# Expert 0's input columns built by TensorE from rows gathered ahead and one-hot products, with the sums of squares moved to other engines

## The diff under test

Expert 0's transposed input (`xT`, 8 pieces of 128 x 512 columns) no longer comes wholly from a gather after the last choice. Rows of the first 12 tiles that expert 0 takes are gathered as soon as their list is known (`gather_early`; a slot that is still empty reads a row of zeros). PE turns them into PSUM with products by the identity (`early_columns`), and adds the rows of the last batch, which are still in SBUF, with one-hot products (`late_rows`); ScalarE, and VectorE has a like helper, copies the pieces out. Only the fifth slot tile is still gathered late. The groups of the choice are now four (8, 4, 2, 2). The sum of squares of w1[0] and w2[0] is the diagonal of a product of their upper 16 bits with themselves on PE (`gram`). The second normalisation's statistics come from the accumulator of the residual add (the sum) and from a Square of the centred row on ScalarE (`square_rows`), in place of bn_stats. Several scalings move between GpSimd, VectorE and ScalarE, the first context matrix waits for the identity only and no longer for all constants, the buffers are laid out anew, and the order of the front's work is new on every engine. In the loop the four loads of the next w1 wait also for 0, 1, 3 and 7 tiles of the current expert's first product, and one load of w2 comes ahead of the last of them. At the loop's start ScalarE also waits for the last store of rows before it writes w2's halves over them.

```diff
-GROUPS = ((0, 8), (8, 12), (12, 16))
+GROUPS = ((0, 8), (8, 12), (12, 14), (14, 16))
+W1_TILES = (0, 1, 3, 7)
...
+        gram_ps = marks_ps[:, P:2 * P]
+        sums_ps = marks_ps[:, 2 * P:2 * P + 1]
+        grams = [gram_ps, mm2[1][:, P:2 * P]]
+        sums_of = [sums_ps, mm2[1][:, 2 * P:2 * P + 1]]
+        early_slots = cut(64, 8, F16).rearrange("p (s c) -> p s c", s=FULL)
+        late_banks = [mm2[0], mm2[1], mm1[1][:, 0, :], mm1[1][:, 1, :], spare_ps, mm1[0][:, 1, :], mm2[0], mm2[1]]
+        late_order = [h * KD + k for k in range(KD) for h in range(2)]
+        on_diagonal = small[:, 7 * P:8 * P]
...
+            def load_w1_part(e, k, after):
+                sp.wait_ge(q["w1_lo"], after * KD + k + 1)
+                if W1_TILES[k] > 0:
+                    alone(sp, q["sp_passed"])
+                    sp.wait_ge(q["mm1_done"], after * NF + W1_TILES[k])
+                sp.dma_start(w1_stage[:, k, :], w1_t[e, :, k, :]).then_inc(w1_in[k], 16)
...
+            def gather_early():
+                pool.wait_ge(q["no_row_in"], 16)
+                pool.wait_ge(q["prod_done"], NT)
+                pool.wait_ge(q["split_out"], 32 * (B - 1))
+                pool.wait_ge(q["early_ready"], 1)
+                alone(pool, q["pool_passed"])
+                for s in range(FULL):
+                    pool.indirect_dma_start(
+                        early_slots[:, s, :], None, xsplit[0:EARLY * P + 1, :],
+                        bass.IndirectOffsetOnAxis(ap=row_early[:, s:s + 1], axis=0)).then_inc(x_got[s], 16)
...
+            def gram(j, k):
+                pe.wait_ge((w1_in, w2_in)[j][k], 16)
+                if j == 1:
+                    pe.wait_ge(q["prod_read"], NT)
+                data = (w1_stage[:, k, :], w2_stage[:, WF * k:WF * (k + 1), :].rearrange("p f d -> p (f d)"))[j]
+                tops = data.bitcast(BF16).rearrange("p (c t) -> p c t", t=2)[:, :, 1]
+                for c in range(NF):
+                    piece = tops[:, c * P:(c + 1) * P]
+                    mm = pe.matmul(grams[j], piece, piece, start=(k == 0 and c == 0), stop=(k == KD - 1 and c == NF - 1),
+                                   skip_group_check=True)
+                mm.then_inc(q["grammed"], 1)
...
-            def turn_slots(s, into):
-                pe.wait_ge(x_got[s], 16)
-                if s >= 2:
-                    pe.wait_ge(xT_in[s - 2], 16)
-                for j in range(2 * KD):
-                    mm = pe.transpose(into[:, j, :], x_slots[:, s, j * P:(j + 1) * P], ident16[:, :])
-                mm.then_inc(q["turned_slots"], 1)
...
+            def early_columns(c):
+                for s in range(FULL):
+                    pe.wait_ge(x_got[s], 16)
+                if c == 0:
+                    pe.wait_ge(q["prod_read"], NT)
+                elif c == 1:
+                    pe.wait_ge(q["sums_read"], 2)
+                elif c < 4:
+                    pe.wait_ge(q["xnT_ready"], NT)
+                elif c == 4:
+                    pe.wait_ge(q["logits_read"], 2)
+                    pe.wait_ge(q["c_kept"], B)
+                elif c == 5:
+                    pe.wait_ge(q["logits_read"], len(GROUPS))
+                else:
+                    pe.wait_ge(xT_in[0], 16)
+                j = late_order[c]
+                for s in range(FULL):
+                    pe.matmul(late_banks[c][:, s * P:(s + 1) * P], early_slots[:, s, j * P:(j + 1) * P], ident16[:, :],
+                              start=(s == 0), stop=False, skip_group_check=True)
+            def late_rows(c, m0, m1):
+                pe.wait_ge(split_ready[B - 1], 2)
+                h, k = late_order[c] // KD, late_order[c] % KD
+                for m in range(m0, m1):
+                    pe.wait_ge(q["onehot_ready"], EARLY + m + 1)
+                    mm = pe.matmul(late_banks[c][:, :], xn_split[:, m, h, k * P:(k + 1) * P], first_onehot(EARLY + m)[:, 0:WIDE],
+                                   start=False, stop=(m == MT - 1), skip_group_check=True)
+                if m1 == MT:
+                    mm.then_inc(q["late_done"], 1)
...
+            gram(1, 0)
+            gram(1, 1)
+            gram(1, 2)
+            place(2)
+            gram(1, 3)
             turn_norm(3, [3])
-            place(0)
-            router(3, [0])
-            router(3, [1])
-            place(1)
             router(3, [2])
+            sums(1)
...
+            late_rows(0, 0, MT)
+            late_rows(1, 0, MT)
+            late_rows(2, 0, MT)
...
+            early_columns(7)
+            late_rows(7, 0, MT)
+            find_rows(13, 16)
             find_gates()
...
-            def square(j, k):
-                act.wait_ge((w1_in, w2_in)[j][k], 16)
-                need(act, q["squared"], j * KD + k)
-                data = (w1_stage[:, k, :], w2_stage[:, WF * k:WF * (k + 1), :].rearrange("p f d -> p (f d)"))[j]
-                nc.scalar.activation(unread, data, ACT.Square, accum_out=squares[:, j, k:k + 1]).then_inc(q["squared"], 1)
...
+            def square_rows(i):
+                act.wait_ge(q["mean2"], norm_of(i) + 1)
+                need(act, q["row_squared"], i - 1)
+                nc.scalar.activation(unread[:, i % 2, :], x_all[:, i, :], ACT.Square, bias=neg_mean[:, i:i + 1],
+                                     accum_out=row_square[:, i:i + 1]).then_inc(q["row_squared"], 1)
...
-            def first_columns(s):
-                act.wait_ge(q["turned_slots"], s + 1)
-                nc.scalar.activation(xT[:, :, s * P:(s + 1) * P], xT_banks[s % 2][:, :, :],
-                                     ACT.Copy).then_inc(xT_in[s], 16)
+            def late_columns(c):
+                columns_wait(act, c)
+                nc.scalar.activation(xT[:, late_order[c], 0:WIDE], late_banks[c][:, :], ACT.Copy).then_inc(xT_in[c // 2], 8)
...
-                                           ALU.mult, ALU.add).then_inc(q["prod_read"], 1)
-                    dve.wait_ge(q["prod_read"], b * MT + m + 1)
-                    alone(dve, q["rows_new"])
-                    last = V.bn_stats(bn2[:, b % 2, m, :], x_tile(b, m))
-                prep.step(last)
...
+            def early_rows():
+                dve.wait_ge(q["found_done"], EARLY)
+                V.tensor_copy(row_early[:, :], found_ps[:, 0:FULL, 0]).then_inc(q["early_ready"], 1)
+            def late_columns(c):
+                columns_wait(dve, c)
+                V.tensor_copy(xT[:, late_order[c], 0:WIDE], late_banks[c][:, :]).then_inc(xT_in[c // 2], 8)
...
+            choose(2)
+            low_w1(0, 1)
+            first_places(2)
             low_rows(3, 0)
+            first_norm(1)
             low_rows(3, 1)
-            first_places(1)
-            first_onehots(8, 12)
-            choose(2)
-            powers()
...
+            choose(3)
+            first_places(3)
+            first_onehots(14, 16)
             low_w1(0, 2)
             low_w1(0, 3)
-            first_norm(1)
```

More of the change, by code:

```diff
@@ L374, in _ @@
             with nc.sync.Fori(0, E - 1) as e:
-                load_w1(e + 1, e * KD)
-                load_w2(e + 1, e * NF)
+                load_w1_part(e + 1, 0, e)
+                load_w1_part(e + 1, 1, e)
+                load_w1_part(e + 1, 2, e)
+                load_w2_part(e + 1, 0, e)
+                load_w1_part(e + 1, 3, e)
+                for k in range(1, KD):
+                    load_w2_part(e + 1, k, e)
                 turn_slots(e + 1)
@@ L417, in context_down, with rows_up, rows_down, low_rows @@
                 by_blocks(b, c_deq[:, b, :]).then_inc(c_ready[b], 1)
-            def rows_down(b, h):
-                pool.wait_ge(q["x_rounded"], 2 * b + h + 1)
+            def rows_up(b, h):
+                pool.wait_ge(q["x_up_ready"], b + 1)
                 half = xq[b % 2][:, 2 * h * D:(2 * h + 2) * D].rearrange("p (j n) -> p j n", n=P)
[L422 to L428, removed]
+                scales = x_up[:, b, 2 * h * KD:(2 * h + 2) * KD].unsqueeze(2).broadcast_to([P, 2 * KD, P])
+                nc.gpsimd.tensor_tensor(half, half, scales, ALU.mult).then_inc(x_upped[b], 1)
+            def rows_down(b, ms):
+                for m in ms:
+                    pool.wait_ge(q["x_rounded"], 2 * b + m // 2 + 1)
+                    tile = xq[b % 2][:, m * D:(m + 1) * D].rearrange("p (j n) -> p j n", n=P)
+                    scales = x_deq[:, b, m * KD:(m + 1) * KD].unsqueeze(2).broadcast_to([P, KD, P])
+                    nc.gpsimd.tensor_tensor(tile, tile, scales, ALU.mult).then_inc(xq_ready[b], 1)
+            def low_rows(b, h):
+                half = slice(2 * h, 2 * h + 2)
+                pool.wait_ge(q["xn_hi"], 2 * b + h + 1)
+                nc.gpsimd.tensor_tensor(xn_split[:, half, 1, :], xn[:, half, :], xn_split[:, half, 0, :],
+                                        ALU.subtract).then_inc(split_ready[b], 1)
+            rows_up(0, 0)
+            rows_up(0, 1)
+            rows_down(0, range(MT))
             context_up(1)
-            context_down(0)
```

(102 more changed lines are left out.)

486 lines of the change are left out of this document (229 added, 257 removed).

## What the kernel has to compute

```python
# first stage, per batch
x = x + tanh(g_xattn) * (quant_1x128(layernorm(x)) @ quant_128x128(ctx).T)     # 512x512 by 512x512

# second stage, all S = 2048 rows together
xr     = layernorm(x)                                   # S x 512
probs  = softmax(xr @ Wg)                               # S x 8
gate_vals, expert_idx = top_k(probs, 2)
pos    = place of the row in its expert's list, in row order; kept = pos < C     # C = 640
dispatched = xr[rows of expert e]                       # 640 x 512
h          = relu(dispatched @ w1[e])                   # 640 x 2048
expert_out = h @ w2[e]                                  # 640 x 512
x = x + tanh(g_ffn) * (gate-weighted sum of each row's two expert outputs)
```

## The kernel as it stood

| what | value |
|---|---|
| time, median of 3 runs | 877.54 us (877.23 to 878.75) |
| time of the profiled execution | 876.25 us |
| its span | 874.6 us |
| PE busy | 808.2 us (92%) |
| DVE (VectorE) busy | 601.5 us (69%) |
| ACT busy | 366.6 us (42%) |
| POOL busy | 235.7 us (27%) |
| first product of the expert loop starts | 166.85 us from the start |
| PE busy, granted clock, 60 to 80 us | 16.13 of 20 us, 0.91 |
| the same, 100 to 110 us | 10.00 of 10 us, 1.00 |
| the same, 150 to 160 us | 4.88 of 10 us, 0.50 |
| the same, 160 to 170 us | 6.41 of 10 us, 0.50 |
| the same, 200 to 290 us | 88.16 of 90 us, 1.00 |

### Its profile

How to read it: one execution, slowest core, us unless ns; L and a number is a source line. 1 busy time by engine, 2 the same in 40 slices (tenths; PEclk the granted TensorE clock), 3 DMA queues, 4 the chain that set the end, 5 groups by cost and what they waited for, 6 DMA issues and landing times.

```text
span 874.6 us, 12004 instructions
## 1 busy us (share of the span) xinstructions
PE 808.2 (92%) x4249; PEld 385.8 (44%) x4250; DVE 601.5 (69%) x958; ACT 366.6 (42%) x586; POOL 235.7 (27%) x208
## 2 busy tenths in 40 slices
PE   0288998699999999999999999999999999999996
PEld 0134567444444444444444444444444444444442
DVE  5999758776577786788577667756785678465430
ACT  4798967543314450434142514251434043404310
POOL 2241341776333033204300331033203320232010
PEclk9999996599999999999999999999999999999998
DMA  8600725584394358527732664255526652522000
GB/s 303 276 0 1 289 97 193 168 224 100 86 272 143 100 131 272 156 96 135 255 124 96 144 230 142 96 144 219 153 96 125 237 156 96 107 62 61 1 26 24
DMA packets 79257, 123.16 MB, mean 141 GB/s; under 512 B 43358, under 2 KB 43374, under 8 KB 75136
## 3 DMA queue, kind: packets, MB, share of 16 engines
q1 hardware_dynamic: 68032, 93.33, 34.6%
q0 software_dynamic: 10912, 29.50, 12.4%
q10 hardware_dynamic: 288, 0.00, 0.0%
HBM read 96.52 MB, written 18.95 MB: 132 GB/s over the span
## 4 chain that ended last, share of the span: by engine, by line
PE 83%; DVE 8%; ACT 3%; DMA 2%; issue 2%; POOL 1%; POOLq 0%; DVEq 0%; ACTq 0%
PE mm L824 38%; PE mm L754 36%; PE mm L541 3%; PE mm L794 2%; PE mm L733 1%; ACT region L882 1%; PE xT_ps L569 1%; PE mm L553 1%; DVE region L1225 1%; DVE region L1229 1%; DVE region L1199 1%; DMA region<-in_x 1%; DMA lists<-notes,goals 1%; DMA region<-x_split,row_next 1%; PE mm L530 1%
## 5 line engine op out<-in xcount | busy, mean ns | idle before, releaser
L824 PE MATMUL mm<-region,w_split 128*128 128x512 f16 x1536 | 335.5, 381 | 1.7 <-ACT region L977 1.7
L754 PE MATMUL mm<-region 128*128 128x512 f16 x1536 | 335.8, 379 | 0.0
L824 PEld LDWEIGHTS mm<-region,w_split 128*128 128x128 f16 x1536 | 150.9, 98 | 185.0 <-issue 5.6
L754 PEld LDWEIGHTS mm<-region 128*128 128x128 f16 x1536 | 148.8, 98 | 181.3 <-issue 4.2
L1108 ACT ACTIVATE region<-mm 128x512 f16<-128x512 f32 x128 | 76.4, 597 | 310.1 <-PE mm L824 310.1
L1531 DVE SCALAR_TENSOR_TENSOR region<-mm,region 128x512 f16<-128x512 f32 x128 | 88.5, 692 | 104.1 <-ACT region L1108 104.1
L467 POOL DMA_INDIRECT out<-region,back_now x40 | 63.9, 1597 | 169.5 <-DVE region L1544 141.3
L1534 DVE SCALAR_TENSOR_TENSOR region<-w_stage,w_scale,region 128x512 f16<-128x512 f32 x128 | 96.2, 752 | 0.0
L1111 ACT ACTIVATE region<-w_stage,w_scale 128x512 f16<-128x512 f32 x128 | 91.2, 712 | 0.0
L1316 DVE TENSOR_REDUCE top<-w_stage 128x1 f32<-128x512 f32 x112 | 76.0, 679 | 1.0 <-DMA w_stage<-in_L_ffn_w 1.0
L1327 DVE SCALAR_TENSOR_TENSOR w_split<-w_stage,w_scale,w_split 128x2048 f16<-128x2048 f32 x32 | 73.7, 2348 | 1.7 <-DVE region L1560 1.7
(11 more groups left out here) (187 smaller groups left out, 562.2 us busy)
## 6 DMA issues: line engine op xcount, KB each, us to landing
w_stage<-in_L_ffn_w SPq DMA_DIRECT2D x64, 1024.0 KB, 6.2
region<-in_x SPq DMA_DIRECT2D x4, 1024.0 KB, 13.2
x_split<-region SPq DMA_DIRECT2D x8, 512.0 KB, 3.9
out<-region SPq DMA_DIRECT2D x4, 1024.0 KB, 6.1
w_stage<-in_ctx SPq DMA_DIRECT2D x2, 1024.0 KB, 11.6
region<-in_ctx SPq DMA_DIRECT2D x2, 1024.0 KB, 15.0
region<-x_split,row_next POOLq DMA_INDIRECT x40, 4.6
region<-out,row_next POOLq DMA_INDIRECT x40, 3.7
```

The source lines that it names most:

```text
L754: mm = pe.matmul(mm2[s % 2][:, :], hidden[:, hh, f, s * P:(s + 1) * P], w2_split[:, wh, f, :], start=(f == 0 and hh + wh == 0), stop=(f == ...
L824: mm = pe.matmul(products(f), w1_split[:, wh, k, f * P:(f + 1) * P], xT[:, xh * KD + k, 0:WIDE], start=(k == 0 and wh + xh == 0), stop=(k ...
```

## Forecast, written ahead of the run

The expert loop was taken as bound by TensorE and to stay at 708 us, with the change acting in the front. Gains of 5 + 5 + 0.6 - 2 + 2 = 10.6 us gave 867 us, between 860 and 874 us.

## Measured

Run time went up by 0.77%.

| what | before | after |
|---|---|---|
| time, median of 14 runs each | 877.64 us (876.42 to 880.20) | 886.04 us (878.77 to 892.66) |
| ratio after to before | | 1.0077, 95% interval 1.0051 to 1.0103 |
| profiled execution, its time | 876.25 us | 885.92 us |
| its span | 874.6 us | 884.1 us |
| PE busy | 808.2 us (92%) | 824.9 us (93%) |

By it the kernel became slower by 0.8%, and its runs lie much further apart. The loop is as long as it was, so the whole 9.5 us of the profiled executions' spans is in the front.

What follows compares the result with a forecast made beforehand.

Steps and rivals of the forecast that it cites:

- the head: Front up to about 90 us: second normalisation's statistics leave VectorE, 4.3 us, with the context's earlier start counted as 5 us saved.
- the tail: Last one-hots to the loop's first product: 32 one-hot products and a copy replace 14.3 us, saving 4 to 7, counted 5.
- fewer one-hots: End of the front: the last group of the choice has half as many one-hots, 0.6 us saved.
- added work: Front: a Square per tile on ScalarE and 64 small products for w2 before the last choice, 2 us lost.
- a busier TensorE: Loop's start: clock above half, thirty products in 6.5 us where they took 9.35 us, about 2 us gained.
- the loop unchanged at 708 us: Loop over the experts: bound by TensorE, no product taken out, so its 708 us stay.
- strongest way to the other side: Late orders and early gather, half-clock one-hot products, w1 loads costing 1 us an expert: about 882 us; slower 0.08.

## Afterwards

### Why the prediction was wrong

The prediction was 867 us, and 886.04 us were measured. Its account was: 5 us gained in the head, 5 us in the tail, 0.6 us by fewer one-hots, 2 us lost to added work, 2 us gained as a busier TensorE would start the loop at a higher clock, and the loop unchanged at 708 us.

**The main cause of the slowdown** is the new way of making expert 0's columns. With the old gather and the old order of the lists' work put back and all else kept, the kernel took 878.81 us, 7.2 us less, and its ratio to before was 1.0017 (0.9989 to 1.0045), against 1.0077 (1.0051 to 1.0103). The new way costs time by two waits that were not in the sum. The head's gain, which should have made up for that, was lost to TensorE's clock and order.

- **The tail was to save 5 us; it grew by 4.0 us. This is the step that failed.** (The tail is the time from the last router product to the loop: 21.2 us before, 25.2 us after.) The prediction set the one-hot products (7 to 10 us, a copy of 0.6 us) against the old 14.3 us between the last one-hots and the loop, and expected some 9 us there; after the change this stretch is 16.2 us (from 159.98 to 176.18 us). The size of the one-hot products was right: they and the gathered rows' last ones ran from 160.11 to 168.9 us, 8.8 us. Left out of the sum were the products that turn the gathered rows, most of which ran just ahead (157.15 to 160.11 us, 3.0 us with the last place products among them). But it took for granted that the one-hots are ready as soon as before, and that the loop starts when the columns are there. Neither is so.

  Ahead of the products TensorE stood idle for 6.2 us, as the list of the first 12 tiles is read out at 143.9 us only, four gathers are issued one after another until 150.55 us, and the last lands 6.35 us later; the last place products, which need no gather, stood behind that wait in the same queue.

  Behind the products there is a second wait. The exponentials had run ahead of the old gather, at 151 us, and most of the gates and lists under it; now all of them ran at the end of the columns or behind them: TensorE waited 3.2 us for them, and 1.4 us for the row counts. With the lists' work put earlier, the loop started at 170.2 us, 6.0 us earlier, and the kernel took 881.26 us, 4.8 us less by the medians and 1.4 us by the ratios to before. In the kernel before, the five gathers were under way from 154.5 us on, and VectorE did most of its 6 us of list work (152.5 to 158.6 us) and 9.1 us of splitting weights in that time; taking the gather away does not take that work away:

```profile
154.54 1.19 POOL L454 DMA_INDIRECT region<-x_split,row_next  x1 [14.04 <-DVE row_next L1369]
158.49 9.13 DVE L1327 SCALAR_TENSOR_TENSOR w_split<-w_stage,w_scale,w_split 128x2048 f16<-128x2048 f32 x4
```

- **The head was to gain 5 us, as the statistics leave VectorE: the size was right as far as tile 12 of 16, the mechanism is not shown.** The attention product of tile 12 ended at 103.4 us and not at 108.3 us. But VectorE was not relieved: in the first 100 us it was busy for 87.2 us, against 86.0 us, as other work came to it. What changed is that TensorE worked without a gap from 60.44 us on, where it had waited again and again up to 90.85 us (busy for 63.5 us of the first 100, against 55.0). No run put the statistics or VectorE's order back alone, so which of them did it stays open. From tile 12 on the gain was lost. Two things did it. One is order: between tile 12 and the last tile there now stand three more tiles' router products (0.8 us each at full clock), four more tiles' turns (0.44 us each) and the first place products (0.6 us), about 5 us of work. The other is the clock, below.
- **"A busier TensorE should start the loop above half clock" was right in a small way** (36 products took 9.95 us, 0.28 us each, where 30 had taken 9.35 us, 0.31 us each), but the loop as a whole was not shorter, and in the front, where the sum had no term for the clock, it cost time. In the profiled execution the granted clock fell to 0.50 (1.2 GHz) at about 88, 109 and 129 us, each time in or just behind a run of two to four tiles' router products, 8 columns wide and 3.3 to 3.6 us long. At the first two TensorE was busy without a gap; ahead of the third it was idle for 0.40 us. The float32 attention products behind them ran at half speed: 9.47 us for sixteen, and 5.58 us for eight, which at full clock take 7.0 and 3.7 us. The kernel before had five of the eight tiles' router products ahead of its last attention product singly between attention products. Its clock fell too, at 111 us behind the run of the other three and at 135 us in another run of three, but there it hit mostly cheap turns and no attention product at length (sixteen took 7.1 us behind the first). Two runs bear on the falls. A kernel that differed only in the order of its tail, and whose clock fell only once up to there, ended its last attention product at 131.4 instead of 137.7 us. And with 96 extra products of 236 columns put among the router's, no fall came from 82 to 140 us, and the last attention product ended at 134.8 us, earlier by 2.9 us with more work ahead of it. So in this profiled execution the falls cost about 6 us in the attention products alone (1.7, 2.4 and 1.9 us, against that run). That the narrow products are the reason, and not something else in these stretches, rests on that one profiled execution. Where they fall differs from run to run: over the runs of the changed kernel the mean granted clock of the fastest two was 0.983 and 0.981 (878.87 and 878.77 us), and that of the one at 890.34 us was 0.966.
- The Trainium skill, "TensorE: Matmul & The Clock Gate", section "What's actually happening", says that a hardware block sets the clock by how busy the array has been of late, at 1.2 or 2.4 GHz, and that the same kernel sees it change at different places from run to run. The two levels and the scatter agree with this case. The rule of the section "HAM oscillation — how this bites in real kernels", that TensorE should have no idle gaps of some length, would have forecast no fall at 109 us, where TensorE showed 2.00 us busy in each 2 us; the measurement decides: the clock fell here behind runs of 8-column products without a gap.
- **The added work was put at 2 us and was larger.** The squares of w2 alone took TensorE 4.49 and 1.08 us, part of it at half clock (with the clock full, 2.91 and 1.08 us in the kernel with the lists' work put earlier), between the last attention product and the last router product; it is why that stretch is not shorter (13.3 us against 13.9 us) though router and place products had been moved out of it.
- The loop was to stay: 707.9 us against 707.8 us. Right. The delayed loads of w1, which the prediction's strongest way to the other side feared at 1 us an expert, cost nothing that shows. That way to 882 us also named an early gather that comes late, which came true, and one-hot products at half clock, which came true for the first of them; the prediction gave it too little weight.

What stays open: how much of the median's 8.4 us is clock and how much tail. The profiled execution says 6 us and 4 us, less a small rest; but the clock's part differs from run to run, and no run took the narrow runs away without adding work or waits. The three executions whose clock fell least (0.981 to 0.983) took 878.8 to 881.2 us, only 1 to 4 us above the median of before; so the clock's share may be as large as that of the columns.

### What to carry to other kernels

Before a long transfer is taken off the path, list what other engines do while it is under way: that work can become the new path, and then has to be moved earlier in the same step. An in-order queue carries a wait to all that stands behind it, so put what waits for a transfer behind what doesn't. Don't collect narrow products into a run ahead of wide ones, scatter them only where the other engines' orders allow it, and look at the granted clock even where TensorE is busy all of the time.

### What the runs showed of the hardware

- The granted clock fell to half in stretches without idle time, behind runs of 8-column float32 products of 3.3 to 3.6 us, in some executions and not in others of the same order, and once behind 60 products one column wide and 16 router products; with 236-column products among them (two for each router product) it did not in the one execution looked at. In the kernel with its router runs taken apart the four falls up to 146 us came at the end of idle stretches of 0.80 to 3.06 us or in the products right behind them.
- Two small operations of VectorE with two inputs in SBUF took six times as long while GpSimd multiplied. In the timeline of the changed kernel:

```profile
26.65 0.17 DVE L1247 RECIPROCAL std<-std 128x4 f32<-128x4 f32 x1
26.81 2.04 POOL L467 TENSOR_TENSOR region<-region 128x512 f32<-128x512 f32 x2 [5.92 <-DVE region L1325]
26.86 1.01 DVE L1248 SCALAR_TENSOR_TENSOR std<-mv,std 128x4 f32<-128x4 f32 x1
27.90 0.96 DVE L1249 SCALAR_TENSOR_TENSOR std<-std 128x4 f32<-128x4 f32 x1
```

  The same two operations took 0.16 us each in the kernel before, where GpSimd was idle. The Trainium skill, "SBUF — State Buffer", section "SBUF: two separate sides", says that of such an operation and one of GpSimd's that reads SBUF the one that starts first has a shared pair of ports for its whole instruction, and the other is blocked; the two durations, each about that of one of GpSimd's two multiplications (2.04 us for both), agree.
